# A gated scan block on one core: the order of loads and of all engines' work ahead of the loop

## The chip, the core and the metric

The kernel runs on one core of a Trainium2 chip. A core has five engines that work side by side and meet through semaphores: TensorE (PE in the profile; its weight loads are PEld), VectorE (DVE), ScalarE (ACT), GpSimd (POOL) and SyncE (SP), which here issues every transfer. Matrix products go to PSUM; GpSimd works on SBUF alone. The metric is the device time of one execution in microseconds, the median of several runs.

## What is computed

The reference, cut to the part that sets the work (128 sequences of 128 tokens, 512 model channels, 1024 inner channels, 16 states):

```python
xr, gate = jnp.split(x @ W_in.T, 2, axis=-1)
xr = xr + t_emb[:, None, :]
xc = silu(conv(xr, W_conv, 4 taps, per channel, causal) + b_conv)
xn = (xc - mu) / jnp.sqrt(var + 1e-05) * ln_g + ln_b
Bm, Cm, dt = jnp.split(xn @ W_xproj.T, 3, axis=-1)
dt = jnp.tanh(dt @ W_dt.T + b_dt) * 0.01
Ad = 1.0 + dt * -jnp.tanh(A_log)
Bd = Bm * jnp.minimum(jnp.linalg.norm(xn, axis=-1, keepdims=True), 1.0)
h = jnp.clip(h * ad[:, :, None] + bd[:, :, None] * xt[:, None, :], -10.0, 10.0)   # scan over tokens
yt = jnp.einsum('bd,bdh->bh', ct, h)
return x + (y + D * xn) * silu(gate) @ W_out.T
```

## The kernel before

The tokens are cut into 64 chunks of 256, and a chunk into two tiles of 128. A loop over 4 sets of sequences with 16 chunks each does both tiles of a chunk in its body. In tile T the scan of T runs (VectorE's `update` on products that TensorE spreads), while the products, convolution, normalisation and coefficients of tile T + 1 are prepared. So all of this has to be done once ahead of the loop, for tile 0, and the input products of the next chunk's first half as well. The change touches that part alone.

Every engine has its own program, written out by hand, and the order of lines is the order of work on that engine. The parts ahead of the loop:

- SyncE (L255 to L325): twelve small loads that count into `loaded` (among them `te`, the conditioning, `wc` and `bc`, the convolution's weights and bias), then `win` (2 MB, the input weights), the tokens `xt` of chunk 0 (512 KB), then late loads: `w_out` (2 MB, staged in `st`) and three rows of 512 KB. The gate's weights (2 MB) are staged in the same place, once `wo_lo` has been split off.
- TensorE (L467 to L502): products that fold the small projections into `wxg`, `s1` and `s2` (L468, L474, L476); four groups of input products (`input_blocks`, first0 to first3; 16 matmuls each in the trace, one group for 256 of the 1024 channels); the turn of the convolved tile (`turn_xc`), its projection (`project_bcd`), two groups for the next chunk (xrA.1 and xrB.1), the turn of the coefficients (`turn_coefs`, `turn_wd`) and a group into `py` (L499) with the zero state of a tile before the first.
- ScalarE (L687 to L713): `start_last` and `scale_last` (the convolution's values from before the chunk), `scale_taps` (it reads one group out of PSUM, times each tap's weight), `wo_hi`, `silu_tile`, `copy_xc`, squares, `normalise`, `high_part`, `wg_hi`, `tanh_dt`, `expand`, `high_coefs`, `copy_coefs`.
- GpSimd (L832 to L846): `start_set` (the bias `cterm` from `te`, `wsum` and `bc`), `convolve` (three adds of taps and one of the bias for each group), the statistics, `affine`, `skip_term`, `low_part`, `norm`.
- VectorE (L973 to L1019): the folding of the projections, clears of many tiles, `wo_lo`, `projections`, `decays`, `input_coefs`, `low_coefs`, `limits`, `wg_lo`.

Input products, turns and projections pass through two PSUM banks, `wb0` and `wb1`. The tables `BEFORE` and `BODY` list the uses of each in order; a use waits until the engine that reads the use before it has counted `bank_free`. A use that moves in a program has to move in the table too.

Of the kernel before, what the change touches and what calls it, by code (L numbers as in the profile page):

```python
# [54 lines left out]
BEFORE = {b: [f"first{b}", f"first{b + 2}"] + [f"{u}.1" for u in HALVES[b] if u not in ("ou", "ga0", "ga1")]  # L55
          for b in HALVES}
# [16 lines left out]
def build(nc, xT, xtok, temb, w_in, w_conv, b_conv, ln_g, ln_b, g_rows, b_rows, d_rows, w_x, w_x3,  # L73
          w_dt, b_dt, a_log, w_out, ident, mask, out):
    with ExitStack() as ctx:  # L75
# [6 lines left out]
        def sem(name):  # L82
            return ctx.enter_context(nc.semaphore(name))
# [71 lines left out]

        loaded = sem("loaded")
        win_loaded = sem("win_loaded")
# [61 lines left out]
        def state(t, g):  # L219

            return st[:, 4 * (t % 2) + g, :] if g < 2 else st[:, g, :]
# [15 lines left out]
        def read_out(name, c):  # L237

            bank, before = bank_use(name, c)
            return bank_free[bank], before + 1  # L240
# [5 lines left out]
        LOADS = 12  # L246
# [5 lines left out]
        def _(sp):  # L252
            for dst, src in ((idn, ident), (wx3, w_x3), (wdt, w_dt), (wc, w_conv), (bc, b_conv), (gcol, ln_g),
                             (bcol, ln_b), (wxg[:, :, 0:NPROJ], w_x), (s2, b_dt), (a2, a_log), (msk, mask), (te, temb[0])):
                sp.dma_start(dst[:], src).then_inc(loaded, 16)  # L255
            sp.dma_start(win[:], w_in[:, :, 0:DI]).then_inc(win_loaded, 16)

            def load_chunk(f, c):

                if c is not None:  # L260
                    sp.wait_ge(*read_out("xrB.0", c))
                sp.dma_start(xt[:], xT[f]).then_inc(xt_loaded, 16)
# [50 lines left out]
            load_chunk(0, None)  # L313
            for dst, src in ((st[:, 0:4, :].rearrange("p a b -> p (a b)").rearrange("p (k x) -> p k x", k=KI), w_out),
                             (grow, g_rows), (brow, b_rows), (drow, d_rows)):
                sp.dma_start(dst[:], src).then_inc(late_loaded, 16)
            sp.wait_ge(setup_raw, 2)
            sp.dma_start(stage_g, w_in[:, :, DI:2 * DI]).then_inc(wg_loaded, 16)
            sp.wait_ge(*read_out("first3", None))
            load_chunk(1, None)  # L320
            load_temb(1)
# [28 lines left out]
        def _(pe):  # L350
            def input_blocks(name, q, part, f, c):

                bank, _ = bank_use(name, c)
                if part == 0:
                    pe.wait_ge(*vacant(name, c))
                    if q in (0, 2):
                        pe.wait_ge(xt_loaded, 16 * f + 16)
                blk = 2 * q + part
                for kd in range(KD):
                    mm = nc.tensor.matmul(wb[bank][:, part * CH:(part + 1) * CH], win[:, kd, blk * P:(blk + 1) * P],  # L360
                                          xt[:, kd, :], start=(kd == 0), stop=(kd == KD - 1))
                if part == 1:
                    mm.then_inc(bank_ready[bank], 1)
# [101 lines left out]

            pe.wait_ge(loaded, 16 * LOADS)
# [4 lines left out]

# [7 lines left out]

            pe.wait_ge(win_loaded, 16)  # L480
            for q in range(4):
                for part in range(2):
                    input_blocks(f"first{q}", q, part, 0, None)
            pe.wait_ge(setup_v, SETUP_V)
            turn_xc(0, 0, 0, 1, None)
# [3 lines left out]
            for part in range(2):  # L489
                input_blocks("xrA.1", 0, part, 1, None)  # L490
            for part in range(2):
                input_blocks("xrB.1", 1, part, 1, None)
            turn_coefs(0, 1, None)
            turn_wd(0, 1, None)

            pe.wait_ge(clip_done, CLIP0)
            for h in range(2):
                for g in range(NG):
                    nc.tensor.matmul(py[g * BSET:(g + 1) * BSET, h * HALF:(h + 1) * HALF], lhc[1][:, g, 0, :],  # L499
                                     state(1, g)[:, h * HALF:(h + 1) * HALF], start=True, stop=False,  # L500
                                     tile_position=(0, g * BSET))
# [51 lines left out]
        def _(act):  # L553
# [132 lines left out]

            act.wait_ge(loaded, 16 * LOADS)  # L687
            nc.scalar.activation(a2[:], a2[:], ACT.Tanh).then_inc(setup_a, 1)
            for q in range(4):
                start_last(q, 0)  # L690
                scale_last(q, 0)
                scale_taps(f"first{q}", q, 0, None)
# [6 lines left out]
            square_deviations(0, 0)  # L699
            normalise(0, 0)  # L700
            square(0, 0)
            high_part(0, 0)
            act.wait_ge(wg_loaded, 16)
            nc.scalar.activation(wg_hi[:].rearrange("p k x -> p (k x)"), stage_g.rearrange("p a b -> p (a b)"), ACT.Copy).then_inc(wg_parts, 1)
            silu_tile(1, 0, 1, None)
            scale_last(0, 1)
            scale_taps("xrA.1", 0, 1, None)
# [3 lines left out]
            scale_taps("xrB.1", 1, 1, None)  # L711
            high_coefs(0, 1, None)
            copy_coefs(0, 0, 1, None)  # L713
            with act.Fori(0, SETS) as s:
# [42 lines left out]
        def _(pool):  # L757
# [73 lines left out]

            pool.wait_ge(loaded, 16 * LOADS)  # L832
            pool.wait_ge(setup_v, SETUP_V)
# [4 lines left out]
            pool.wait_ge(late_loaded, 16 * LATE_LOADS)  # L838
            mean(0, 1, None)
            inverse_std(0)  # L840
            affine(0, 0)
            skip_term(0, 0, 1, None)
            low_part(0, 0)
            norm(0)
# [32 lines left out]
        def _(dve):  # L877
# [94 lines left out]

            dve.wait_ge(loaded, 16 * LOADS)  # L973
            nc.vector.memset(st[:, 4, 0:P], 1.0)
# [9 lines left out]
            nc.vector.tensor_tensor(wxg[:, :, 0:NPROJ], raw, gcol[:].unsqueeze(2).to_broadcast([P, KI, NPROJ]), ALU.mult).then_inc(setup_v, 1)  # L984
            dve.wait_ge(setup_t, 2)
            nc.vector.tensor_copy(s1[:], px[1][:, 0:NPROJ])
            nc.vector.tensor_tensor(s2[:], px[1][:, HALF:HALF + NPROJ], s2[:], ALU.add)
            dve.wait_ge(setup_a, 1)
            nc.vector.tensor_scalar(a2[:], a2[:], -0.01, None, ALU.mult)
            nc.vector.tensor_reduce(wsum[:], wc[:], AX_X, ALU.add)  # L990
            nc.vector.memset(st[:, 4:6, :], 0.0)
            nc.vector.memset(expo[:, 0:1], -0.5)
            nc.vector.memset(expo[:, 1:2], 0.5)
            nc.vector.memset(expo[:, 2:3], -1.0 / DI)
            nc.vector.memset(dx[1][:], 0.0)
            nc.vector.memset(sg[:], 0.0)
            nc.vector.memset(py[:], 0.0)
            nc.vector.memset(wd[:].bitcast(F32), 0.0)
            nc.vector.memset(stack[:].bitcast(F32), 0.0)
            nc.vector.memset(pcar[:], 1.0)  # L1000
            nc.vector.memset(zero[:], 0.0)
            nc.vector.memset(lhc[0][:], 0.0)
            nc.vector.memset(lhc[1][:], 0.0).then_inc(setup_v, 1)
# [113 lines left out]
```

## Time and profile before

| what | value |
|---|---|
| median of 3 runs | 4888.41 us (4887.89 to 4890.87) |
| the profiled execution | 4890.35 us |
| its span | 4888.5 us |
| PE busy | 4757.0 us (97%) |
| POOL busy | 3267.4 us (67%) |
| DVE busy | 3631.4 us (74%) |
| ACT busy | 2955.7 us (60%) |

The span reaches from the first to the last instruction in the profile. Busy is the time in which an engine had at least one instruction under way. The shares are means over the whole run; ahead of the loop, which begins at about 105 us, they are others, so that stretch is read from its timeline. In the trace one matmul of the program stands as two.

### The profile page before, as it was taken

What the parts mean: (1) busy time and instruction counts of PE and PEld (TensorE: products, weight loads), DVE (VectorE), ACT (ScalarE), POOL (GpSimd) and SP (SyncE); (2) the same over time, 40 slices, a digit from 0 to 9 for tenths busy, and PEclk for the clock granted to TensorE, in tenths of its full rate; (3) what the DMA queues carried; (4) which work ended last, traced back from release to release, by engine and by line L of the source; (5) the groups of instructions that cost most, each with busy time, mean ns of one, the idle gap of its engine ahead of it and who ended that gap; (6) DMA issues with size and microseconds to landing.
All of it is one profiled execution on the core that took longest, in us unless ns stands there. A gap on an engine that the chain in (4) does not pass through costs nothing. (4 is left out here: it accounts for less than half of the span.)

```text
span 4888.5 us, 93741 instructions
## 1 busy us (share of the span) xinstructions
PE 4757.0 (97%) x27759; PEld 2961.4 (61%) x27759; DVE 3631.4 (74%) x4913; ACT 2955.7 (60%) x7734; POOL 3267.4 (67%) x2739
## 2 busy tenths in 40 slices
PE   5999999999999999999999999999999999999999
PEld 4666666666666666666666666666666666666665
DVE  2777777777777777777777777777777777777776
ACT  5656655665665566566556656655665665566565
POOL 4666666666666666666666666666666666666666
PEclk7999999999999999999999999999999999999999
DMA  2121112212212211211122122122112211211221
GB/s 96 67 81 67 67 70 76 69 62 82 71 62 75 76 64 67 80 68 67 69 78 69 62 82 71 62 74 76 64 67 79 70 67 68 78 69 62 82 71 63
DMA packets 192412, 348.00 MB, mean 71 GB/s; under 512 B 33280, under 2 KB 99840, under 8 KB 192272
## 3 DMA queue, kind: packets, MB, share of 16 engines
q1 hardware_dynamic: 192400, 347.86, 20.3%
q8 instruction: 5, 0.08, 0.0%
q14 instruction: 7, 0.06, 0.0%
HBM read 111.01 MB, written 33.82 MB: 30 GB/s over the span
## 5 line engine op out<-in xcount | busy, mean ns | idle before, releaser
L955 DVE CUSTOM_DVE_ANT_0 st<-px,st,lim 128x1024 f32<-128x1024 f32 x2032 | 2635.9, 1339 | 744.3 <-PE px L427 487.3
L773 POOL TENSOR_TENSOR tap<-tap,later 128x512 f32<-128x512 f32 x786 | 1023.4, 1302 | 52.1 <-ACT later L593 10.8
L360 PE MATMUL wb<-xt,win 128*128 128x256 f32 x4192 | 996.7, 386 | 14.0 <-ACT later L593 12.5
L441 PE MATMUL py<-st,lhc 128*32 128x512 f32 x8208 | 986.9, 598 | 1.7 <-DVE yt_lo L970 1.7
L360 PEld LDWEIGHTS wb<-xt,win 128*128 128x128 f32 x4192 | 769.8, 191 | 151.7 <-issue 48.3
L427 PE MATMUL px<-stack,cf 32*128 32x512 f32 x4096 | 749.6, 443 | 61.9 <-DVE st L955 47.2
L593 ACT ACTIVATE later<-wb,wc 128x256 f32<-128x256 f32 x1572 | 646.3, 502 | 0.0
L427 PEld LDWEIGHTS px<-stack,cf 32*128 32x128 f32 x4096 | 302.9, 183 | 411.2 <-DVE st L955 246.1
L441 PEld LDWEIGHTS py<-st,lhc 128*32 128x32 f32 x8208 | 214.0, 109 | 497.3 <-issue 491.6
L782 POOL TENSOR_TENSOR nmean<-sums 128x1 f32<-128x1 f32 x129 | 24.9, 193 | 721.5 <-ACT xn L609 721.5
L798 POOL TENSOR_TENSOR xn<-xn,grow 128x1024 f32<-128x1024 f32 x129 | 307.3, 2382 | 294.8 <-ACT xn L620 294.8
L394 PE MATMUL wb<-wg_hi,xg_hi 128*128 128x512 f32 x1024 | 441.9, 432 | 1.6
L460 PE MATMUL wb<-wo_hi,yt_hi 128*128 128x512 f32 x1032 | 439.3, 426 | 1.6 <-DVE yt_lo L970 1.6
L574 ACT ACTIVATE later<-last,wc 128x32 f32<-128x32 f32 (+2 forms) x1572 | 419.5, 380 | 6.6 <-POOL tap L777 4.4
L819 POOL TENSOR_TENSOR xn<-xn,xhi 128x1024 f32<-128x1024 f32 x129 | 309.7, 2401 | 165.5 <-ACT xhi L664 165.3
L394 PE MATMUL wb<-wg_hi,xg_lo 128*128 128x512 f32 x1024 | 405.7, 396 | 0.0
L460 PE MATMUL wb<-wo_hi,yt_lo 128*128 128x512 f32 x1032 | 405.1, 393 | 0.0
L394 PE MATMUL wb<-wg_lo,xg_hi 128*128 128x512 f32 x1024 | 404.9, 395 | 0.0
L460 PE MATMUL wb<-wo_lo,yt_hi 128*128 128x512 f32 x1032 | 404.1, 392 | 0.0
L653 ACT ACTIVATE sg<-wb 128x512 f32<-128x512 f32 x256 | 151.6, 592 | 388.4 <-PE wb L394 388.4
L685 ACT ACTIVATE cf<-wb 128x512 fp32r<-128x512 f32 x129 | 77.4, 600 | 505.6 <-PE wb L413 505.6
L460 PEld LDWEIGHTS wb<-wo_hi,yt_hi 128*128 128x128 f32 x1032 | 193.7, 188 | 246.9 <-issue 216.6
(106 smaller groups left out, 7029.0 us busy)
## 6 DMA issues: line engine op xcount, KB each, us to landing
stack<-xhi SPq DMA_DIRECT2D x1032, 128.0 KB, 2.0
stack<-xn SPq DMA_DIRECT2D x516, 128.0 KB, 2.0
xt<-in_xT SPq DMA_DIRECT2D x66, 512.0 KB, 4.0
res<-in_xtok SPq DMA_DIRECT2D x129, 256.0 KB, 2.6
out<-res SPq DMA_DIRECT2D x129, 256.0 KB, 2.3
sg<-in_xT SPq DMA_DIRECT2D x128, 256.0 KB, 3.0
win<-in_w_in SPq DMA_DIRECT2D x1, 2048.0 KB, 7.9
st<-in_w_out SPq DMA_DIRECT2D x1, 2048.0 KB, 12.8
```

Of the source, the lines that this page charges most:

```text
L360: mm = nc.tensor.matmul(wb[bank][:, part * CH:(part + 1) * CH], win[:, kd, blk * P:(blk + 1) * P], xt[:, kd, :], start=(kd == 0), stop=(kd ...
L394: mm = nc.tensor.matmul(wb[bank][:], a[:, kd, :], b[:, kd, cols], start=(kd == 0 and a is xg_hi and b is wg_hi), stop=(kd == KD - 1 and a ...
L427: mm = nc.tensor.matmul(px[i][:, h * HALF:(h + 1) * HALF], cf[p][rows, t, :], stack[rows, t, h * HALF:(h + 1) * HALF], start=True, stop=Tr ...
L441: mm = nc.tensor.matmul(py[g * BSET:(g + 1) * BSET, h * HALF:(h + 1) * HALF], lhc[p][:, g, t, :], state(t, g)[:, h * HALF:(h + 1) * HALF], ...
L460: mm = nc.tensor.matmul(wb[bank][:], a[:, blk, :], b[:, blk, :], start=(blk == 0 and b is wo_hi and a is yt_hi), stop=(blk == KI - 1 and a ...
L574: ins = nc.scalar.activation(later[q % 2][tap - 1][:, part, :, 0:tap], last[:, blk, :, TAPS - 1 - tap:], ACT.Copy, scale=wc[:, blk, TAPS - ...
L593: ins = nc.scalar.activation(dst.rearrange("p n (j t) -> p n j t", j=TPC), src[:, part, :, :, :], ACT.Copy, scale=wc[:, blk, TAPS - 1 - ta ...
L653: nc.scalar.activation(sg[:, h * HALF:(h + 1) * HALF], wb[bank][:], ACT.Silu)\
L773: nc.gpsimd.tensor_tensor(acc, acc, later[q % 2][tap - 1][:, :, :, 0:n].rearrange("p k n x -> p (k n) x"), ALU.add)\
L798: nc.gpsimd.tensor_tensor(xn[p][:], xn[p][:], grow[:], ALU.mult).then_inc(aff_step, 1)
L819: nc.gpsimd.tensor_tensor(xn[p][:], xn[p][:], xhi[:].bitcast(F32), ALU.subtract).then_inc(lo_done, 1)
L955: nc.vector._custom_dve(ADD_SAT, out=state(t, g), in0=px[i % 2][:], in1=before, s0=lim[p][:, 0, col:col + 1], s1=lim[p][:, 1, col:col + 1] ...
```

## The change

No computation is taken out. Seven things move, and two semaphores come in:

- SyncE issues the tokens first, then the first half of `win` by columns, `te`, `wc` and `bc` (these three count into the new `first_loaded`), the second half of `win`, and the nine other small loads (`loaded`). The next tokens and `te` are loaded as soon as the products of first3 are done and ahead of the gate's weights. Before, they came behind these and waited until first3 had been read out.
- TensorE does first0 and first1, then the first of the folding products, first2 and first3, and then the two others. The group into `py` stands ahead of the first turn, and reads the cleared `dx1` in place of the state. `turn_coefs` comes between xrA.1 and xrB.1. xrB.1 uses bank 0 instead of bank 1.
- ScalarE starts all four quarters' values early; the `tanh` of `a2` follows the second taps. The second tile's SiLU comes ahead of `normalise`, the taps of xrA.1 ahead of `square`, `wg_hi` behind `expand`, and the taps of xrB.1 behind `copy_coefs`.
- GpSimd waits for `first_loaded` and the new `wsum_done` instead of all loads and all clears; the wait for `setup_v` stands ahead of `mean`. `norm` comes ahead of `low_part`.
- VectorE clears most tiles first, without waiting for a load, then sums `wc`. Only `st[4:6]` and `dx1` are cleared at the end.

On TensorE, from its first instruction to the loop, before (`win` and `xt` are input weights and tokens, `wxg` the projection's weights, `xct` the convolved tile, `sg` holds the coefficients to be turned, `idn` is the identity):

```order
L468 MATMUL px<-wdt,dx 128x16 x8
L474 MATMUL px<-wxg,st 128x48 x8
L476 MATMUL px<-dx,st 128x48 x8
L360 MATMUL wb<-xt,win 128x256 x32
L372 MATMUL wb<-idn,xct 128x128 x8
L381 MATMUL wb<-wxg,xct 128x48 x8
L360 MATMUL wb<-xt,win 128x256 x16
L405 MATMUL wb<-idn,sg 128x128 x3
L413 MATMUL wb<-idn,wd 128x128 x4
L499 MATMUL py<-st,lhc 32x512 x8
```

and the same place in the changed kernel:

```order
L365 MATMUL wb<-xt,win 128x256 x16
L478 MATMUL px<-wdt,dx 128x16 x8
L365 MATMUL wb<-xt,win 128x256 x16
L486 MATMUL px<-wxg,st 128x48 x8
L488 MATMUL px<-dx,st 128x48 x8
L494 MATMUL py<-dx,lhc 32x512 x8
L377 MATMUL wb<-idn,xct 128x128 x8
L386 MATMUL wb<-wxg,xct 128x48 x8
L365 MATMUL wb<-xt,win 128x256 x8
L410 MATMUL wb<-idn,sg 128x128 x3
L365 MATMUL wb<-xt,win 128x256 x8
L418 MATMUL wb<-idn,wd 128x128 x4
```

The input products moved to the front with one folding group between them, the group into `py` from the end to the middle, and the turn of the coefficients between the next chunk's two groups.

On ScalarE, from the square of the deviations on, before (`q` and `sg` hold the projections and their expansion; `xhi` takes squares, then the high part):

```order
L616 ACTIVATE xhi,ssq<-xn,nmean 128x1024
L620 ACTIVATE xn<-xn,nmr,rstd 128x1024
L660 ACTIVATE xhi,nsq<-xn 128x1024
L664 ACTIVATE xhi<-xn 128x1024
L704 ACTIVATE wg_hi<-st 128x4096
L602 ACTIVATE xct<-tap 128x1024
```

and in the changed kernel:

```order
L621 ACTIVATE xhi,ssq<-xn,nmean 128x1024
L607 ACTIVATE xct<-tap 128x1024
L625 ACTIVATE xn<-xn,nmr,rstd 128x1024
L579 ACTIVATE later_1<-last,wc 128x32
...
L665 ACTIVATE xhi,nsq<-xn 128x1024
L669 ACTIVATE xhi<-xn 128x1024
L630 ACTIVATE q<-q 128x16
```

The SiLU (`xct`) moved ahead of `normalise`, the start values and taps of xrA.1 (in part left out here) ahead of the square, and `wg_hi` is no longer between the high part and the tanh of `q`.

The diff, cut to its core:

```diff
-BEFORE = {b: [f"first{b}", f"first{b + 2}"] + [f"{u}.1" for u in HALVES[b] if u not in ("ou", "ga0", "ga1")]
-          for b in HALVES}
+BEFORE = {0: ["first0", "first2", "tr0.1", "xp.1", "xrB.1"],
+          1: ["first1", "first3", "tr1.1", "xrA.1", "sm.1", "wt.1"]}
...
             load_chunk(0, None)
+            sp.dma_start(win[:, :, 0:HALF], w_in[:, :, 0:HALF]).then_inc(win_loaded, 16)
+            for dst, src in ((te, temb[0]), (wc, w_conv), (bc, b_conv)):
+                sp.dma_start(dst[:], src).then_inc(first_loaded, 16)
+            sp.dma_start(win[:, :, HALF:DI], w_in[:, :, HALF:DI]).then_inc(win_loaded, 16)
+            for dst, src in ((wx3, w_x3), (wdt, w_dt), (bcol, ln_b), (gcol, ln_g), (wxg[:, :, 0:NPROJ], w_x),
+                             (idn, ident), (s2, b_dt), (a2, a_log), (msk, mask)):
+                sp.dma_start(dst[:], src).then_inc(loaded, 16)
...
+            sp.wait_ge(*filled("first3", None))
+            load_chunk(1, None)
+            load_temb(1)
             sp.wait_ge(setup_raw, 2)
             sp.dma_start(stage_g, w_in[:, :, DI:2 * DI]).then_inc(wg_loaded, 16)
-            sp.wait_ge(*read_out("first3", None))
-            load_chunk(1, None)
-            load_temb(1)
...
+            for q in range(2):
+                for part in range(2):
+                    if q == 0 and part == 0:
+                        pe.wait_ge(win_loaded, 32)
+                    input_blocks(f"first{q}", q, part, 0, None)
             pe.wait_ge(loaded, 16 * LOADS)
...
+            for h in range(2):
+                for g in range(NG):
+                    nc.tensor.matmul(py[g * BSET:(g + 1) * BSET, h * HALF:(h + 1) * HALF], lhc[1][:, g, 0, :],
+                                     dx[1][:, h * HALF:(h + 1) * HALF], start=True, stop=False,
...
             for part in range(2):
                 input_blocks("xrA.1", 0, part, 1, None)
+            turn_coefs(0, 1, None)
             for part in range(2):
                 input_blocks("xrB.1", 1, part, 1, None)
-            turn_coefs(0, 1, None)
             turn_wd(0, 1, None)
...
+            act.wait_ge(first_loaded, 16 * FIRST_LOADS)
+            start_last(0, 0)
+            scale_last(0, 0)
+            start_last(1, 0)
+            scale_last(1, 0)
+            start_last(2, 0)
+            start_last(3, 0)
+            scale_taps("first0", 0, 0, None)
+            scale_taps("first1", 1, 0, None)
...
             square_deviations(0, 0)
+            silu_tile(1, 0, 1, None)
             normalise(0, 0)
+            scale_last(0, 1)
+            scale_taps("xrA.1", 0, 1, None)
             square(0, 0)
             high_part(0, 0)
...
             tanh_dt(0, 1, None)
             expand(0)
             scale_last(1, 1)
-            scale_taps("xrB.1", 1, 1, None)
+            act.wait_ge(wg_loaded, 16)
+            nc.scalar.activation(wg_hi[:].rearrange("p k x -> p (k x)"), stage_g.rearrange("p a b -> p (a b)"), ACT.Copy).then_inc(wg_parts, 1)
             high_coefs(0, 1, None)
             copy_coefs(0, 0, 1, None)
+            scale_taps("xrB.1", 1, 1, None)
...
-            pool.wait_ge(loaded, 16 * LOADS)
-            pool.wait_ge(setup_v, SETUP_V)
+            pool.wait_ge(first_loaded, 16 * FIRST_LOADS)
+            pool.wait_ge(wsum_done, 1)
             start_set(0)
...
+            dve.wait_ge(first_loaded, 16 * FIRST_LOADS)
+            nc.vector.tensor_reduce(wsum[:], wc[:], AX_X, ALU.add).then_inc(wsum_done, 1)
             dve.wait_ge(loaded, 16 * LOADS)
...
             nc.vector.memset(st[:, 4:6, :], 0.0)
...
+            nc.vector.memset(dx[1][:], 0.0).then_inc(setup_v, 1)
             dve.wait_ge(setup_v, SETUP_V)
```

## Rows read from the trace of the kernel before

**Rows 1.** Windows ahead of the loop and from it on: window, length, busy time (count).

```profile
core 0: us, PE busy (x) PEld busy (x) DVE busy (x) ACT busy (x) POOL busy (x), PEclk, DMA share, GB/s
0.00:105.07 105.07, 48.81 (x192) 39.05 (x193) 24.87 (x42) 51.81 (x131) 45.26 (x41) 0.74 0.29 109
105.07:4888.00 4782.93, 4708.18 (x27572) 2922.39 (x27568) 3606.49 (x4871) 2903.85 (x7603) 3222.10 (x2698) 1.00 0.20 70
```

**Rows 2.** Timeline, VectorE: start, duration, engine, line; first two chunks' reads and the last.

```profile
108.46 1.22 DVE L961 TENSOR_TENSOR dx<-py,dx 128x1024 f32<-128x1024 f32 x1
...
182.80 1.21 DVE L961 TENSOR_TENSOR dx<-py,dx 128x1024 f32<-128x1024 f32 x1
...
4869.41 1.22 DVE L961 TENSOR_TENSOR dx<-py,dx 128x1024 f32<-128x1024 f32 x1 [1.82 <-PE py L441]
```

**Rows 3.** DMA issues ahead of the loop: count, size, us from issue to landing.

```profile
win<-in_w_in SPq DMA_DIRECT2D x1, 2048.0 KB, 7.9
st<-in_w_out SPq DMA_DIRECT2D x1, 2048.0 KB, 12.8
```

**Rows 4.** Timeline ahead of the first SiLU; brackets: idle before, and what ended it.

```profile
0.73 0.39 SPq L255 DMA_DIRECT2D idn<-in_ident  x1
...
20.02 12.11 PE L360 MATMUL wb<-xt,win 128*128 128x256 f32 x48
...
21.10 1.76 DVE L991 MEMSET st<- 128x2048 f32 x1 [0.38 <-issue]
...
25.09 0.33 ACT L587 ACTIVATE last<-wb 128x192 f32<-128x192 f32 x1 [14.57 <-PE wb L360]
...
27.10 1.25 ACT L593 ACTIVATE later<-wb,wc 128x256 f32<-128x256 f32 x3
...
32.27 0.61 POOL L760 TENSOR_TENSOR cterm<-te,wsum 128x256 f32<-128x256 f32 x1 [31.84 <-DVE lhc L1003]
...
38.57 3.80 POOL L773 TENSOR_TENSOR tap<-tap,later 128x512 f32<-128x512 f32 x3
...
42.45 1.07 POOL L777 TENSOR_TENSOR tap<-tap,cterm 128x512 f32<-128x512 f32 x1
...
48.88 3.67 ACT L694 ACTIVATE wo_hi<-st 128x4096 fp32r<-128x4096 f32 x1
...
52.58 4.65 DVE L1008 TENSOR_TENSOR wo_lo<-st,wo_hi 128x4096 fp32r<-128x4096 f32 x1 [20.46 <-ACT wo_hi L694]
53.03 5.13 POOL L777 TENSOR_TENSOR tap<-tap,cterm 128x512 f32<-128x512 f32 x1
...
58.19 1.06 ACT L602 ACTIVATE xct<-tap 128x1024 f32<-128x1024 f32 x1 [4.34 <-POOL tap L777]
```

**Rows 5.** Timeline from the first SiLU to the loop.

```profile
61.32 3.65 PE L381 MATMUL wb<-wxg,xct 128*128 128x48 f32 x16
...
65.25 1.24 ACT L620 ACTIVATE xn<-xn,nmr,rstd 128x1024 f32<-128x1024 f32 x1 [1.31 <-POOL nmr L794]
...
71.37 1.06 ACT L660 ACTIVATE xhi<-xn 128x1024 f32<-128x1024 f32 x1 [4.88 <-POOL xn L800]
...
73.51 3.60 ACT L704 ACTIVATE wg_hi<-st 128x4096 fp32r<-128x4096 f32 x1
...
82.93 6.01 PE L360 MATMUL wb<-xt,win 128*128 128x256 f32 x16 [10.74 <-ACT later L593]
...
83.33 1.91 ACT L640 ACTIVATE sg<-q,msk 128x48 f32<-128x48 f32 x8
...
85.15 1.57 ACT L574 ACTIVATE later<-last,wc 128x32 f32<-128x32 f32 x6
...
95.46 0.40 ACT L678 ACTIVATE wd<-wb 128x256 fp32r<-128x256 f32 x1 [3.23 <-DVE wb L923]
...
97.31 4.41 DVE L1017 TENSOR_TENSOR wg_lo<-st,wg_hi 128x4096 fp32r<-128x4096 f32 x1
...
101.83 3.31 PE L499 MATMUL py<-st,lhc 128*32 128x512 f32 x16 [4.38 <-DVEq L1019]
```

**Rows 6.** Window at the products into `py`: length, PE busy, granted clock, DMA share, GB/s.

```profile
101.80:102.80 1.00, 0.97 (x8) 0.50 0.00 0
```

More of the change, by code:

```diff
@@ L154, in build @@
         wb = [psum(f"wb{p}", [P, HALF]) for p in range(2)]
+        first_loaded = sem("first_loaded")
         loaded = sem("loaded")
+        wsum_done = sem("wsum_done")
         win_loaded = sem("win_loaded")
@@ L244, in half_before @@
             return 1 - j, c - 1 if j == 0 else c
-        LOADS = 12
+        FIRST_LOADS = 3
+        LOADS = 9
         LATE_LOADS = 4
@@ L252, in _ @@
         def _(sp):
[L253 to L256, printed above, removed]
             def load_chunk(f, c):
@@ L470, in _ @@
             mm.then_inc(setup_t, 1)
+            for q in range(2, 4):
+                for part in range(2):
+                    input_blocks(f"first{q}", q, part, 0, None)
             pe.wait_ge(setup_v, 3)
@@ L478, in _ @@
             mm.then_inc(setup_t, 1)
[L480 to L483, printed above, removed]
             pe.wait_ge(setup_v, SETUP_V)
+            for h in range(2):
+                for g in range(NG):
+                    nc.tensor.matmul(py[g * BSET:(g + 1) * BSET, h * HALF:(h + 1) * HALF], lhc[1][:, g, 0, :],
+                                     dx[1][:, h * HALF:(h + 1) * HALF], start=True, stop=False,
+                                     tile_position=(0, g * BSET))
             turn_xc(0, 0, 0, 1, None)
@@ L490, in _ @@
                 input_blocks("xrA.1", 0, part, 1, None)
+            turn_coefs(0, 1, None)
             for part in range(2):
                 input_blocks("xrB.1", 1, part, 1, None)
-            turn_coefs(0, 1, None)
             turn_wd(0, 1, None)
[L496 to L501, printed above, removed]
             pe.wait_ge(wg_parts, 2)
@@ L685, in copy_coefs @@
                 nc.scalar.activation(cf[p][:].rearrange("p t x -> p (t x)"), wb[bank][:], ACT.Copy).then_inc(bank_free[bank], 1)
+            act.wait_ge(first_loaded, 16 * FIRST_LOADS)
[7 more added lines that the diff above has]
+            scale_taps("first1", 1, 0, None)
             act.wait_ge(loaded, 16 * LOADS)
             nc.scalar.activation(a2[:], a2[:], ACT.Tanh).then_inc(setup_a, 1)
-            for q in range(4):
-                start_last(q, 0)
+            for q in range(2, 4):
                 scale_last(q, 0)
@@ L699, in _ @@
             square_deviations(0, 0)
+            silu_tile(1, 0, 1, None)
             normalise(0, 0)
+            scale_last(0, 1)
+            scale_taps("xrA.1", 0, 1, None)
             square(0, 0)
             high_part(0, 0)
[L703 to L707, printed above, removed]
             tanh_dt(0, 1, None)
@@ L838, in _ @@
             pool.wait_ge(late_loaded, 16 * LATE_LOADS)
+            pool.wait_ge(setup_v, SETUP_V)
             mean(0, 1, None)
@@ L842, in _ @@
             skip_term(0, 0, 1, None)
+            norm(0)
             low_part(0, 0)
-            norm(0)
             convolve("xrA.1", 0, 1, None)
@@ L971, in low_yg @@
                     .then_inc(yt_low, 1)
+            nc.vector.memset(expo[:, 0:1], -0.5)
+            nc.vector.memset(expo[:, 1:2], 0.5)
+            nc.vector.memset(expo[:, 2:3], -1.0 / DI)
+            nc.vector.memset(sg[:], 0.0)
+            nc.vector.memset(py[:], 0.0)
+            nc.vector.memset(wd[:].bitcast(F32), 0.0)
+            nc.vector.memset(pcar[:], 1.0)
+            nc.vector.memset(zero[:], 0.0)
+            nc.vector.memset(lhc[0][:], 0.0)
+            nc.vector.memset(lhc[1][:], 0.0)
+            nc.vector.memset(stack[:].bitcast(F32), 0.0)
+            nc.vector.memset(st[:, 4, 0:P], 1.0)
+            dve.wait_ge(first_loaded, 16 * FIRST_LOADS)
+            nc.vector.tensor_reduce(wsum[:], wc[:], AX_X, ALU.add).then_inc(wsum_done, 1)
             dve.wait_ge(loaded, 16 * LOADS)
-            nc.vector.memset(st[:, 4, 0:P], 1.0)
             nc.vector.tensor_copy(st[:, 5, :].rearrange("p (k x) -> p k x", k=KI), bcol[:].unsqueeze(2).to_broadcast([P, KI, P]))\
@@ L984, in _ @@
             nc.vector.tensor_tensor(wxg[:, :, 0:NPROJ], raw, gcol[:].unsqueeze(2).to_broadcast([P, KI, NPROJ]), ALU.mult).then_inc(setup_v, 1)
+            dve.wait_ge(setup_a, 1)
+            nc.vector.tensor_scalar(a2[:], a2[:], -0.01, None, ALU.mult)
             dve.wait_ge(setup_t, 2)
@@ L987, in _ @@
             nc.vector.tensor_tensor(s2[:], px[1][:, HALF:HALF + NPROJ], s2[:], ALU.add)
-            dve.wait_ge(setup_a, 1)
-            nc.vector.tensor_scalar(a2[:], a2[:], -0.01, None, ALU.mult)
-            nc.vector.tensor_reduce(wsum[:], wc[:], AX_X, ALU.add)
             nc.vector.memset(st[:, 4:6, :], 0.0)
[L992 to L1003, printed above, removed]
+            nc.vector.memset(dx[1][:], 0.0).then_inc(setup_v, 1)
             dve.wait_ge(setup_v, SETUP_V)
```

## The prediction

> **What bounds the kernel now.** I read the windows of the whole run first, then the loop's period, then the timeline ahead of the loop, engine by engine. The windows split the run in two: up to 105.07 us nothing of the loop runs, and TensorE is busy for 48.81 of 105.07 us; from there it is busy for 4708.18 of 4782.93 us, at full granted clock [rows 1]. The loop is TensorE's and the edit doesn't touch it: its read of the scan's result begins at 108.46, 182.80 and, 64 chunks on, 4869.41 us [rows 2], so the first chunk takes 74.34 us and the mean one 74.39. The loop is in its steady rhythm from the start, and the start is what can be won: a loop that begins x us earlier ends x us earlier.
>
> The front, up to the first SiLU at 58.19 us, is a chain that hops between engines [rows 4]. The weights `win` are issued behind twelve small loads and take 7.9 us [rows 3]; the input products begin at 20.02, behind three products for the projection weights. ScalarE begins the taps at 25.09 and needs 3.27 us for one quarter (25.09 to 27.10 + 1.25). GpSimd stands idle for 31.84 us, until VectorE has cleared everything, and only then (32.27) prepares the bias and adds the taps: three adds and a last one, 38.57 to 43.52, so 4.95 us a quarter. The fourth quarter's last add takes 5.13 instead of 1.07 us: VectorE's subtraction for `wo_lo` (52.58, 4.65 us) began 0.45 us ahead of it, and the add ends 0.93 us after that subtraction's end.
>
> The back, from 58.19 to the loop's first product at 105.07 (46.88 us; the windows [rows 1] meet there), is mostly ScalarE in order [rows 5]: normalise 65.25, square 71.37, `wg_hi` 73.51 to 77.11, taps, `expand` to 85.24, taps again, `high_coefs` 95.46; then VectorE's `wg_lo` 97.31 to 101.72, and 3.31 us of products into `py` ahead of the loop.
>
> **Part by part: the front.** The token load is now the first issue (0.73 us [rows 4]) and `win` comes in two halves behind it. TensorE's first wait asks for both halves, so splitting alone frees nothing. 2708 KB lie up to the second half (512 of tokens, 2048 of `win`, 148 of three small loads). The bounds come from the row of `win`: 7.9 us if the rest hides, 10.4 if time goes by bytes (7.9 x 2708/2048); so the products begin at 8.6 to 11.2 us. I take T0 = 10.2, near the upper end, as five issues stand in one queue.
>
> First quarter: a group of 16 products takes 6.01 us where TensorE comes from a long wait [rows 5]; I take 5.9, ready at T0 + 6. Taps to T0 + 9.3. GpSimd's bias is ready long before, since its wait is now on VectorE's column sum behind the early clears, all beside the loads. If that cover were gone, two operations of 0.61 us would show. From T0 + 9.3 GpSimd adds four quarters back to back, 4 x 4.95 = 19.8, to T0 + 29.1. ScalarE's waits fit under it: its four tap groups need 13.1 us and its start values 1.6 each, and it ends the fourth at about T0 + 24.1, as GpSimd ends the third.
>
> Does `wo_lo` still collide? ScalarE's `wo_hi` (3.67) ends at T0 + 27.8. VectorE also has to be free: TensorE does the two weight products only behind the fourth input group, which ends at about T0 + 17.5. They take 3.65 each at half clock (the projection at 61.32, the same shape [rows 5]), less at full clock, to which the input blocks should have brought it; then 3.5 us of copies and two clears (the longer is 1.76 [rows 4]). That frees VectorE at T0 + 25.3 at full clock or T0 + 28.3 at half clock. The fourth last add starts at T0 + 28.0. I take full clock: `wo_lo` goes first at T0 + 27.9, the add waits, and the front ends at T0 + 33.4 = 43.6 instead of 58.19. That is 14.6 us won. In the other case it ends at T0 + 29.1, and 4.3 us more are won.
>
> In the trace the two engines take turns by whole instructions (5.13 us against 1.07 [rows 4]). The Trainium skill, "SBUF — State Buffer", section "Who interferes with whom", says the same: whichever of VectorE and GpSimd starts first holds the shared port pair for its whole instruction and the other blocks. By that rule alone a start of `wo_lo` that slips behind the add costs the front nothing; that is the second case above.
>
> **Part by part: the back,** with S for the SiLU's start. The second half's SiLU (1.06 [rows 4]) now stands ahead of normalise on ScalarE and waits for the projection, whose products end at S + 6.8 (64.97). So normalise starts at S + 7.9 instead of S + 7.1, and the affine adds on GpSimd behind it end at S + 14.0 instead of S + 13.2: a new cost of 0.8. Under these adds ScalarE does the next chunk's start values (1.57 [rows 5]) and taps. The next tokens no longer come late, since their load waits for the fourth input group and not for the taps. But TensorE begins these 16 products behind the projection, at half clock, and needs 5.7 to 6.0 us, so they are ready at S + 12.7 and the taps end at S + 16.0. Square, behind them, starts at S + 16.0 instead of S + 14.0: another 2.0 us, or nothing if the clock has risen by then.
>
> From square, 2.1 us to both parts' end (71.37 to 73.51), then `tanh_dt` and `expand` without `wg_hi`, a SiLU and taps between: S + 20.4. Start values 1.6, `wg_hi` 3.60: S + 25.6. Its load is issued when `wo_lo` ends, before S, and lands some 8 us later (7.9 for as many bytes [rows 3]); cover 15 us. VectorE's decays (over by 95.46 before) lie under `wg_hi`. `high_coefs`, `low_coefs`, limits: 1.4; `wg_lo` at S + 27.0, 4.41 us, ends S + 31.4. TensorE's second product group (xrB) stands ahead of `turn_wd`, and copying the coefficients ends at S + 28.8, under `wg_lo`. The last taps (to S + 32.1) are first needed some 2 us into the loop. Loop entry, 0.6 us, was hidden under the `py` products and now shows: S + 32.0, against 46.88. That is 14.9 us won.
>
> **What is given back.** The 3.31 us of products into `py` moved to where TensorE waits anyway (behind the clears, before the SiLU ends). But they also brought the clock up: they ran at 0.50 [rows 6], and the loop after them at 1.00 [rows 1]. Now the loop follows a wait of 3 to 4 us. By the 3.31 us, about half of which would do at twice the clock, the loop's first microseconds at half clock cost some 1.5 us; the bounds are 0 and 3. GpSimd ends the xrB adds at S + 37.0, about when the loop first wants it (4.6 us in); I allow 0.5.
>
> The Trainium skill, "TensorE: Matmul & The Clock Gate", Part 1, states that the half rate is the default and that activity lifts it, which speaks against this one move. The trace agrees in kind: 0.50 at 101.8 after the wait. By the rule the 1.5 us are paid, without it they are 0; the sum differs by 1.5 us.
>
> **The sum.** 14.6 + 14.9 - 1.5 - 0.5 = 27.5 us. The profiled execution took 4890.35 us, 1.85 over its span of 4888.5 and 1.9 over the median of 4888.41. It would take 4862.9; carried to the median, 4860.9. I forecast 4861.
>
> **Rivals.**
> (1) `wo_lo` comes after the last add: 27.5 + 4.3 = 31.8, 4856.6 us. For it: the margin is 0.1 to 0.5 us at half clock. Against: TensorE comes straight from dense blocks.
> (2) The loads don't come in order: `win` shares with the 2 MB and three 512 KB loads queued behind. Against: `win` took 7.9 us and the equal 2048 KB issued behind it 12.8 [rows 3], as in-order service would have it. If T0 were 20, as the products' start is now, the front would end at 53.4 and the win be 17.7: 4871 us.
> (3) The back's waits take the place of those removed: TensorE's blocks and ScalarE's taps, now ahead of square and of `turn_wd`, each stall by a group (6.0 + 3.3), and T0 is late too. 27.5 - 9.3 - 9.8 = 8.4: 4880, within 0.2%.
> (4) Slower: GpSimd enters the loop behind its time and a tile's last add (1.07) stays in TensorE's way in each of 128 tiles: 137 - 27 = 110 us, 4998. It decides from 0.21 us a tile. For it: GpSimd is the last to be ready. Against: it is busy for 3222.10 of 4782.93 us in the loop, so it catches up within a few tiles, and the order within the loop stays.
> That the change doesn't do what it says is excluded by the order, but for rival 2.
>
> **How the numbers follow.** Forecast 0.61, (1) 0.22, (2) 0.09, (3) 0.05, (4) 0.03. The bound for "same", 0.2% (9.8 us), is about what a measurement of this kernel can tell from no change. The forecast's terms span 23 to 31 us: T0 from 8.6 to 11.2, square's wait 0 to 2, the clock 0 to 3, GpSimd's lateness 0 to 1.5. With (1) at its fastest, 37 us, the low end is 4851; (2) makes the high end 4872. Left out: (3), (4) and the slowest of (2). Faster 0.92, same 0.05, slower 0.03.
>
> **What would show it.** The first input product at 8.6 to 11.2 us; four add groups on GpSimd without a gap from about 19.5; the last add stretched to about 5 us, beside `wo_lo`; the SiLU at 43 to 44 us; square right behind taps; `wg_lo` as the last wait ahead of the loop; the loop's first product at 75 to 77 us at half clock; the period unchanged at 74.4 us a chunk. It is wrong if the first products start past 14 us, if ScalarE idles over 3 us behind the SiLU for more than the projection, or if the period moves by over 0.1 us.

## The result, and the profile after

The changed kernel takes 4866.52 us (median of 6 runs, 4865.56 to 4867.49) against 4890.68 us of the kernel before beside it (6 runs, 4887.89 to 4890.94). The ratio is 0.9952, with a 95% interval of 0.9942 to 0.9963: 24.2 us won. The forecast was 4861 us (4851 to 4872), and 27.5 us won.

The first view of the profile after is the windows ahead of the loop and from it on; columns as in [rows 1]. The profiled execution took 4867.29 us, its span is 4865.4 us.

```profile
0.00:78.75 78.75, 44.34 (x192) 35.43 (x192) 25.35 (x42) 51.58 (x131) 40.86 (x38) 0.80 0.41 145
78.75:4865.00 4786.25, 4711.06 (x27568) 2923.56 (x27568) 3606.96 (x4871) 2904.00 (x7603) 3226.79 (x2702) 1.00 0.20 70
```

The stretch ahead of the loop is 26.32 us shorter, 78.75 for 105.07, with the same count of matmuls in it; the loop's is 3.3 us longer by its boundaries (the second window ends at the whole microsecond). Where these come from is seen on VectorE's reads that [rows 2] show for before:

```profile
83.04 1.23 DVE L975 TENSOR_TENSOR dx<-py,dx 128x1024 f32<-128x1024 f32 x1 [0.82 <-PE py L446]
...
158.14 1.21 DVE L975 TENSOR_TENSOR dx<-py,dx 128x1024 f32<-128x1024 f32 x1
...
4845.09 1.22 DVE L975 TENSOR_TENSOR dx<-py,dx 128x1024 f32<-128x1024 f32 x1 [1.82 <-PE py L446]
```

From the loop's first product to the first read it is 4.29 us instead of 3.39; the first chunk takes 75.10 us instead of 74.34; the 63 others 4686.95 instead of 4686.61. So 0.90 + 0.76 + 0.34 = 2.0 us of the 26.3 are given back, nearly all in the first chunk, and 24.3 are left at the last read (4869.41 - 4845.09). The loop's period didn't change: in the thirteen traces of this document the 63 later chunks take 4685.5 to 4687.0 us, so the 0.34 is within their spread.

Behind the last read this pair of traces loses another 1.2 us, 20.31 us to the end of the span for 19.09. That stretch takes 18.94 to 20.41 us in the thirteen traces, and 18.94 in a repeat of the changed kernel, so it is spread too; a time can stray by as much from it alone.

The front, timeline up to the first SiLU, answering [rows 4]:

```profile
10.90 0.61 POOL L773 TENSOR_TENSOR cterm<-te,wsum 128x256 f32<-128x256 f32 x1 [10.47 <-DVE wsum L1000]
...
13.05 9.70 PE L365 MATMUL wb<-xt,win 128*128 128x256 f32 x32 [13.05 <-DMA win<-in_w_in]
...
19.33 0.33 ACT L592 ACTIVATE last<-wb 128x192 f32<-128x192 f32 x1 [3.24 <-PE wb L365]
...
22.74 3.81 POOL L786 TENSOR_TENSOR tap<-tap,later 128x512 f32<-128x512 f32 x3 [10.53 <-ACT later L598]
...
41.33 4.66 DVE L1023 TENSOR_TENSOR wo_lo<-st,wo_hi 128x4096 fp32r<-128x4096 f32 x1 [2.51 <-ACT wo_hi L707]
...
41.78 5.13 POOL L790 TENSOR_TENSOR tap<-tap,cterm 128x512 f32<-128x512 f32 x1
...
46.95 1.06 ACT L607 ACTIVATE xct<-tap 128x1024 f32<-128x1024 f32 x1 [4.35 <-POOL tap L790]
```

The brackets tell the chain: products wait for `win` alone, GpSimd for taps, the SiLU for GpSimd. The bias is ready at 12.2 us, 10.5 us before GpSimd's first adds. The last add still takes 5.13 us, 0.45 us behind `wo_lo`, as before. The back, timeline from the SiLU (S = 46.95) into the loop, answering [rows 5]:

```profile
53.52 6.47 PE L365 MATMUL wb<-xt,win 128*128 128x256 f32 x16
...
54.78 1.23 ACT L625 ACTIVATE xn<-xn,nmr,rstd 128x1024 f32<-128x1024 f32 x1
...
63.11 1.11 ACT L665 ACTIVATE xhi<-xn 128x1024 f32<-128x1024 f32 x1
...
69.15 3.60 ACT L723 ACTIVATE wg_hi<-st 128x4096 fp32r<-128x4096 f32 x1
...
73.59 4.42 DVE L1032 TENSOR_TENSOR wg_lo<-st,wg_hi 128x4096 fp32r<-128x4096 f32 x1
...
78.75 0.73 PE L432 MATMUL px<-stack,cf 32*128 32x512 f32 x4 [4.01 <-DVEq L1034]
79.41 3.48 PE L446 MATMUL py<-st,lhc 128*32 128x512 f32 x16
```

Normalise starts at S + 7.8, square at S + 16.2, `wg_lo` at S + 26.6, the loop at S + 31.8. The 16 products into `py` in the loop's first tile take 3.48 us.

### The profile page after: what moved, and what is told of

It is laid out like the page before. It is cut to its first block and busy times, and to the rows that moved or that the text cites. A ratio compares the mean times of both kernels' runs of the same rounds, so it can differ in the third digit from the quotient of the medians.

```text
span 4865.4 us, 93550 instructions
## 1 busy us (share of the span) xinstructions
PE 4755.4 (98%) x27759; PEld 2959.0 (61%) x27759; DVE 3632.3 (75%) x4913; ACT 2955.6 (61%) x7734; POOL 3267.7 (67%) x2739
## 5 line engine op out<-in xcount | busy, mean ns | idle before, releaser
L365 PE MATMUL wb<-xt,win 128*128 128x256 f32 x4192 | 998.3, 387 | 13.1 <-DMA win<-in_w_in 13.1
L795 POOL TENSOR_TENSOR nmean<-sums 128x1 f32<-128x1 f32 x129 | 24.9, 193 | 710.9 <-ACT xn L614 710.9
```

## The experiments

Each ran beside the kernel before. "Won" is the difference of the two medians measured side by side. The changed kernel wins 24.2 us, and 24.1 in a repeat, while its own medians were 4866.5 and 4864.9. Experiments 1 to 4, 5 to 8 and 9 to 11 ran on three different chips, so absolute times are weak across these groups. A difference of 1 to 2 us between kernels is told by positions in a trace, and by times only in part.

**1. Products behind their own half of the weights.**

```diff
-            sp.dma_start(win[:, :, 0:HALF], w_in[:, :, 0:HALF]).then_inc(win_loaded, 16)
+            sp.dma_start(win[:, :, 0:HALF], w_in[:, :, 0:HALF]).then_inc(win_first, 16)
...
-                        pe.wait_ge(win_loaded, 32)
+                        pe.wait_ge(win_first, 16)
...
+            pe.wait_ge(win_loaded, 16)
             for q in range(2, 4):
```

> The changed kernel, but the two halves of the input weights count into semaphores of their own, and TensorE's first two groups, which read only the first half of the columns, wait for that half alone. Theory (the second half, landing at 13.0 us, sets the start of the whole front): the first half lands at about 10, the first group is read from 16.3 instead of 19.3 us (ScalarE's start values end at 16.1), GpSimd's four add groups move with it, the loop's first product stands at about 75.7 instead of 78.75, and the time is about 3 us under the changed kernel's 4866.5, near 4863.5. Rival (the front is set by something else, the folding products or the other small loads): the first group starts earlier, but GpSimd's adds move by less than 1 us and the time stays within 1 us of 4866.5.

Measured: 4863.48 us, 25.8 won. Its timeline:

```profile
9.25 9.20 PE L366 MATMUL wb<-xt,win 128*128 128x256 f32 x32 [9.25 <-DMA win<-in_w_in]
...
43.24 1.06 ACT L609 ACTIVATE xct<-tap 128x1024 f32<-128x1024 f32 x1 [4.37 <-POOL tap L792]
...
74.50 0.96 PE L433 MATMUL px<-stack,cf 32*128 32x512 f32 x4 [4.29 <-DVEq L1036]
```

A start 3.8 us earlier moves the SiLU by 3.7 and the loop by 4.25 (0.5 of it from the first two groups, 9.20 us for 9.70). The landing of the second half set the front; by the times the gain is 1.6 to 3.0 us.

**2. The weights in one transfer.**

```diff
-            sp.dma_start(win[:, :, 0:HALF], w_in[:, :, 0:HALF]).then_inc(win_loaded, 16)
+            sp.dma_start(win[:], w_in[:, :, 0:DI]).then_inc(win_loaded, 16)
...
-            sp.dma_start(win[:, :, HALF:DI], w_in[:, :, HALF:DI]).then_inc(win_loaded, 16)
...
-                        pe.wait_ge(win_loaded, 32)
+                        pe.wait_ge(win_loaded, 16)
```

> The changed kernel, but the input weights come in one transfer of 4 KB rows right behind the tokens, as before, with the three small loads behind it. Theory (rows of 2 KB are what slows the loads: 280 to 350 GB/s at 6 to 13 us, against 410 and more for the 4 KB rows behind them): the weights land at 10.5 to 11 us instead of 13.0, and the time is 2 to 2.5 us under 4866.5, near 4864.2. Rival (the queue's start, the tiny rows of the small loads or the issues themselves slow them): the first product still starts at 12.5 us or later and the time stays at 4866.

Measured: 4864.84 us, 24.5 won, not told apart from the changed kernel by time. Its DMA issues and its timeline have:

```profile
win<-in_w_in SPq DMA_DIRECT2D x1, 2048.0 KB, 10.2
```

```profile
11.51 9.81 PE L364 MATMUL wb<-xt,win 128*128 128x256 f32 x32 [11.51 <-DMA win<-in_w_in]
```

Windows of the changed kernel (length, granted clock, DMA share, GB/s), with halves in 2 KB rows landing up to 13 us, and last the longer rows that follow:

```profile
4.00:5.00 1.00, 1.00 0.76 188
...
7.00:8.00 1.00, 1.00 1.05 282
8.00:9.00 1.00, 1.00 1.02 305
...
15.00:16.00 1.00, 1.00 0.95 410
```

And of this experiment, with one transfer in 4 KB rows landing up to 11.5 us:

```profile
4.00:5.00 1.00, 1.00 0.97 373
...
8.00:9.00 1.00, 1.00 0.94 336
```

The DMA engines are busy at 282 and 305 GB/s as at 410. One transfer starts the products 1.5 us earlier, between the two expectations, and that is half of the 2.9 us by which the start was missed. Row length as its cause isn't shown: the edit also puts the three small loads behind the weights and takes one issue away. The rates overlap (375 GB/s from 9 to 10 us with halves, 309 with one transfer). And SyncE was at the issue of the second half from 3.84 to 5.77 us, while the DMA engines were less busy than with one transfer. Row length, small loads and slow issues were not tried apart, and the other half of the 2.9 us stays open as well.

**3. `wo_lo` behind GpSimd's adds.**

```diff
+            dve.wait_ge(conv_done, 4)
             dve.wait_ge(wo_rounded, 1)
```

> The changed kernel, but VectorE's subtraction for wo_lo waits until GpSimd has ended its fourth group of adds. Theory (the two engines take turns by whole instructions, and the last add's 5.13 us instead of 1.07 is this wait, on the path): the add takes 1.07 us, the first SiLU starts at about 42.9 instead of 46.95 us, the loop's first product at about 74.7, and the time is 4 us under 4866.5, near 4862.4. Rival (the wait is off the path, or comes back later: wo_lo, and with it the load of the gate's weights, ends 1 to 2 us later and holds up the back): the SiLU is earlier but the loop's start moves by less than 1 us.

Measured: 4862.18 us, 27.1 won. Its timeline:

```profile
40.75 1.07 POOL L790 TENSOR_TENSOR tap<-tap,cterm 128x512 f32<-128x512 f32 x1
...
41.86 1.06 ACT L607 ACTIVATE xct<-tap 128x1024 f32<-128x1024 f32 x1 [0.31 <-POOL tap L790]
...
73.40 0.73 PE L432 MATMUL px<-stack,cf 32*128 32x512 f32 x4 [4.15 <-DVEq L1035]
```

The add is back at 1.07 us, and the loop starts 5.35 us earlier; 4.06 are the add's, and 1.1 come from the first two groups of products (8.58 us here, 9.70 there, from the same start). The later `wo_lo` holds up nothing. That the engine which issues first keeps the shared ports for its whole instruction is what the Trainium skill, "SBUF — State Buffer", section "Who interferes with whom", states. The trace agrees, with 5.13 against 1.07 us.

**4 and 5. TensorE busy ahead of the loop.** The products into `py` behind `turn_wd`, once and twice:

```diff
             turn_wd(0, 1, None)
+            for again in range(2):
+                for h in range(2):
...
+                                         dx[1][:, h * HALF:(h + 1) * HALF], start=True, stop=again == 0,
```

> The changed kernel, but the products into py stand right behind the turn of wd, in TensorE's 4 us wait ahead of the loop, instead of ahead of the first turn. Theory (the loop's first products at half clock are what the loop's start gives back, 3.48 us for the first py group against 1.92 before): the loop's first product stays at 78.7 us, the first py group takes about 1.9 us, and the time is 1.5 us under 4866.5, near 4865.0, or up to 2.4 us under it if the first tile's other 0.8 us hang on the clock too. Rival (the clock isn't raised by these, or the products push the loop's start): the first py group still takes 3.4 us, or the loop starts later, and the time is 4866.5 or above.

> The changed kernel, but the products into py (on zeros) are done twice behind the turn of wd, in TensorE's wait ahead of the loop, and not ahead of the first turn. With one such group there (the run before) TensorE still waited for 2.4 us and the clock fell to half in the loop's first microseconds. Theory (the fall comes from the wait, and the loop's first products at half clock cost 1.5 us): two groups at full clock fill 73 to 77 us, the wait shrinks below 1 us, the loop's first py group takes 1.9 us instead of 3.5, and the time is about 1.5 us under the changed kernel's 4866.5, near 4865. Rival (these small products don't hold the clock): the first py group still takes 3.4 us and the time stays at 4866.

Measured: once 4865.94 us, 23.4 won; twice 4863.98, 24.9 won. Timeline of once, then of twice:

```profile
73.10 1.92 PE L504 MATMUL py<-dx,lhc 128*32 128x512 f32 x16
77.43 0.92 PE L432 MATMUL px<-stack,cf 32*128 32x512 f32 x4 [2.41 <-DVEq L1034]
78.28 3.37 PE L446 MATMUL py<-st,lhc 128*32 128x512 f32 x16
```

```profile
74.63 3.64 PE L505 MATMUL py<-dx,lhc 128*32 128x512 f32 x32
78.87 0.74 PE L432 MATMUL px<-stack,cf 32*128 32x512 f32 x4 [0.59 <-issue]
79.53 1.92 PE L446 MATMUL py<-st,lhc 128*32 128x512 f32 x16
```

And windows of the loop's start (length, PE busy, granted clock, DMA share, GB/s), first with a wait of 2.41 us:

```profile
77.00:78.00 1.00, 0.57 (x4) 0.91 0.00 0
78.00:79.00 1.00, 1.00 (x6) 0.50 0.00 0
```

then with one of 0.59 us:

```profile
79.00:80.00 1.00, 1.00 (x10) 1.00 0.00 0
```

Experiment 4's theory failed: the clock was at 1.00 already in the wait and fell behind it, when work had begun again. With the wait filled in experiment 5 it doesn't fall, and the `py` group takes 1.92 us: 1.56 us are the clock's price, as forecast. Experiment 5 has both twice the products and a shorter wait, so the two aren't told apart, and experiment 6 has a longer wait behind which the clock stays up. The Trainium skill, "TensorE: Matmul & The Clock Gate", Part 1, has the half rate as default and activity as what lifts it. The trace agrees in kind: 0.50 behind the wait of 2.41 us, 1.00 where it was filled.

**6. ScalarE's order in the back undone.**

```diff
-            silu_tile(1, 0, 1, None)
             normalise(0, 0)
-            scale_last(0, 1)
-            scale_taps("xrA.1", 0, 1, None)
             square(0, 0)
             high_part(0, 0)
+            silu_tile(1, 0, 1, None)
+            scale_last(0, 1)
+            scale_taps("xrA.1", 0, 1, None)
```

> The changed kernel, but ScalarE's order in the back as before: the second SiLU, the start values and the taps of xrA behind the high part again (wg_hi stays behind expand). Theory (this order hides 5.9 us of ScalarE's work under GpSimd's affine adds and gives 2.9 of them back, since square starts at S + 16.1 instead of S + 13.2): square starts 2.9 us earlier, but expand ends about 3 us later, and the time is 3 us over 4866.5, near 4869.5. Rival (the back is set by wg_hi and wg_lo or by TensorE, not by this order): the time stays within 1 us of 4866.5.

Measured: 4868.33 us, 20.5 won, 3.7 less than the change. Its timeline (S = 47.81), and a window of the loop's start (length, PE busy, granted clock, DMA share, GB/s):

```profile
61.02 1.06 ACT L665 ACTIVATE xhi<-xn 128x1024 f32<-128x1024 f32 x1 [4.88 <-POOL xn L813]
...
82.39 0.74 PE L432 MATMUL px<-stack,cf 32*128 32x512 f32 x4 [3.55 <-DVEq L1034]
83.05 1.92 PE L446 MATMUL py<-st,lhc 128*32 128x512 f32 x16
```

```profile
83.00:84.00 1.00, 1.00 (x14) 1.00 0.00 0
```

Square starts at S + 13.2, the loop at S + 34.6 instead of S + 31.8: 2.8 us, the 3 that the steps gave. But here the clock stayed at 1.00 behind a wait of 3.55 us, and the first products into `py` took 1.92 us. At the second chunk's first read only 1.5 us of the 2.8 are left (160.51, S + 112.7, against 158.14, S + 111.2, in the change). So the order's worth is 2.8 us up to the loop; the 3.7 of the times is more than the trace accounts for.

**7. The products into `py` last, as before.**

```diff
             turn_wd(0, 1, None)
+            pe.wait_ge(clip_done, CLIP0)
+            for h in range(2):
...
             pe.wait_ge(wg_parts, 2)
```

> The changed kernel, but the products into py stand right ahead of the loop behind wg_lo, as before. Theory (moving them saves 3.3 us less the 0.6 of loop entry that they hid, and gives back 1.5 to 1.7 us by the clock): the loop's first product comes 2.7 us later, the first py group takes 1.9 us, and the time is 0.5 to 1.2 us over 4866.5, near 4867.4. Rival (the move is worth its full 3.3 us and the clock costs nothing): 4869.8.

Measured: 4865.66 us, 23.2 won, 1.0 less than the change, though by absolute time 0.9 us faster. Its timeline (S = 46.64):

```profile
77.28 2.78 PE L505 MATMUL py<-dx,lhc 128*32 128x512 f32 x16 [3.68 <-DVEq L1035]
79.99 1.22 PE L432 MATMUL px<-stack,cf 32*128 32x512 f32 x4
81.14 2.13 PE L446 MATMUL py<-st,lhc 128*32 128x512 f32 x16
```

The loop starts at S + 33.35, 1.55 us later, and its `py` group takes 1.35 us less. At the second chunk's first read 0.6 us are left (158.44, S + 111.8). The rival's 3.3 us is excluded; this move alone was worth nothing that the times can tell.

**8. The clears alone, on the kernel before.** VectorE clears first, GpSimd waits for the sum of `wc`:

```diff
             pool.wait_ge(loaded, 16 * LOADS)
-            pool.wait_ge(setup_v, SETUP_V)
+            pool.wait_ge(wsum_done, 1)
             start_set(0)
```

> The kernel before with one part of the change: VectorE clears first and sums the convolution's weights right behind the loads, and GpSimd waits for that sum, not for all clears; loads and the order of the other engines stay as before. Theory (GpSimd's wait of 31.8 us is on the front's path from the first taps, read at 28.4, to 33.66): its first adds start at 28.5, the first SiLU at about 53.4 instead of 58.2, and the time is 5 us under the kernel before, near 4885.5. Rival (the adds wait for taps and start values anyway, so the lead is lost): the SiLU moves by less than 2 us and the time stays at 4889.

Measured: 4886.35 us (11 runs, 4885.07 to 4887.11) against 4888.86 (15 runs, 4887.78 to 4890.85), 2.5 won, half of what was expected; the ratio's interval, 0.9985 to 1.0003, just includes no change. Its timeline:

```profile
29.09 3.81 POOL L774 TENSOR_TENSOR tap<-tap,later 128x512 f32<-128x512 f32 x3 [18.09 <-ACT later L594]
...
34.52 3.82 POOL L774 TENSOR_TENSOR tap<-tap,later 128x512 f32<-128x512 f32 x3 [0.47 <-ACT later L594]
...
54.55 1.06 ACT L603 ACTIVATE xct<-tap 128x1024 f32<-128x1024 f32 x1 [4.33 <-POOL tap L778]
```

The adds start 4.6 us earlier, the SiLU only 3.6. GpSimd now waits half a microsecond for taps at each group, since ScalarE makes `start_last` between groups. The change also moves these ahead, and its GpSimd has no such waits. The loop starts 2.6 us earlier (102.50), as the back took 1.1 us longer in this trace.

**9. TensorE busy ahead of the first SiLU.** The same products four times where the change has them once:

```diff
+            for again in range(4):
+                for h in range(2):
...
+                                         dx[1][:, h * HALF:(h + 1) * HALF], start=True, stop=again < 3,
```

> The changed kernel, but the products into py (on zeros) are done four times ahead of the first turn, so that TensorE is busy until the first SiLU ends. Theory (the back's new waits, the second SiLU on the projection and square on the taps of xrA, come from TensorE's half clock): the turn, the projection and xrA run at full clock (1.1, 2.0 and 3.4 us instead of 1.94, 3.65 and 6.5), square starts at about S + 13.2 instead of S + 16.2, and the time is 2.9 us under the changed kernel, near 4863.6. Rival (the order itself costs these waits, whatever the clock): square stays at S + 16 and the time within 1 us of 4866.5.

Measured: 4864.93 us, 24.1 won. Its timeline (S = 47.35):

```profile
51.84 3.69 PE L365 MATMUL wb<-xt,win 128*128 128x256 f32 x16
...
59.89 1.06 ACT L666 ACTIVATE xhi<-xn 128x1024 f32<-128x1024 f32 x1
...
76.45 0.96 PE L432 MATMUL px<-stack,cf 32*128 32x512 f32 x4 [4.28 <-DVEq L1035]
```

xrA takes 3.69 us, square starts at S + 12.5 and the loop at S + 29.1, 2.7 us sooner than in the change and 2.2 sooner than in its repeat (S + 31.3). The back's new waits were the clock's. The times don't show it: in this trace the first groups took 9.86 us, and 8.69 in the repeat beside it, 1.2 us that hide part of it there. By the times this run is inconclusive.

**10 and 11. All together, and the changed kernel again.** Experiments 1 and 3, with two groups into `py` ahead of the first turn and two behind `turn_wd`; the other run has no edit.

> The changed kernel with what was found put together: first groups behind their own half of the weights, wo_lo behind GpSimd's fourth adds, two groups of products into py ahead of the first turn and two behind the turn of wd. If the gains add (3.0, 4.3, 2.0 and up to 2.9): the loop's first product at 67 to 69 us and the time near 4855. If one wait takes another's place (the load of the gate's weights, or wg_hi, comes last instead): 4858 to 4861.

> The changed kernel as it is, beside the two others on the same chip. It should repeat 4866.5, with the first input product at 13 to 14 us and the loop's first at 78 to 79; how far it strays bounds what the other runs can tell, 1 us by the spread so far.

Measured: together 4854.69 us (4853.06 to 4857.24), ratio to before 0.9927 (0.9914 to 0.9941), 34.3 won; the changed kernel again 4864.86 us, 24.1 won. Timeline of all together:

```profile
10.71 8.97 PE L366 MATMUL wb<-xt,win 128*128 128x256 f32 x32 [10.71 <-DMA win<-in_w_in]
...
17.23 0.33 ACT L601 ACTIVATE last<-wb 128x192 f32<-128x192 f32 x1
...
70.86 0.72 PE L433 MATMUL px<-stack,cf 32*128 32x512 f32 x4
71.51 1.92 PE L447 MATMUL py<-st,lhc 128*32 128x512 f32 x16
```

This version is 10.2 us faster than the changed kernel beside it. The gains add to within 2 us of the 12.2 expected. The loop's first product came at 70.86 us, not at 67 to 69: the first half landed at 10.71 us, 1.5 later than in experiment 1. And ScalarE, busy with start values up to 17.1 us, reads the first group with no idle ahead of it, so GpSimd's adds start 9.9 us behind the first products (20.63) instead of 8.6 in experiment 3. That is a new wait, of up to 1.3 us. The repeat strays 1.7 us by absolute time, more than the 1 us expected.

## Why the prediction was right or wrong

- **The loop unchanged, the start worth its time:** right. The period is the same; 26.3 us at the loop's first product become 24.3 at its last read.
- **T0, the first input products:** wrong, and the step that cost the most. Forecast 10.2 us, bounded at 8.6 to 11.2; measured 13.05, and 13.1 to 14.1 in the other runs with both halves and one wait. The bound scaled the row of `win` by bytes, as if two halves with three small loads between them cost what one transfer does, and let the five issues move T0 only within that bound; the issue of the second half ended at 5.77 us. The split as a whole is 1.5 of the 2.9 us (experiment 2); which part of it, and the rest, is open. With 0.5 us of the front more and 0.2 of the back less, this step makes up nearly the whole of the 3.3 us by which the win fell short of the forecast. The SiLU (46.95 for 43 to 44) and the loop's first product (78.75 for 75 to 77) missed their ranges by it; the time stayed within its own, which was made wide for rivals (1) and (2).
- **The front behind T0:** right in mechanism, 33.9 us for 33.4. GpSimd adds without gaps, `wo_lo` collides (shown by experiment 3). Of the 0.5, 0.2 is an add stretched to 1.27 us.
- **The back:** right, 31.8 us for 32.0, with the two new costs at their places (normalise S + 7.8 for 7.9, square S + 16.2 for 16.0). Experiment 6 shows the order's gain, and experiment 9 the clock as the reason for the delay.
- **What is given back:** 2.0 us, as forecast, but made up otherwise. From the loop's first product to the second chunk's first read it is 79.39 us, for 77.73 before and 77.76 in experiment 5, where the clock was held: about 1.6 are the clock, and 0.34 the spread of the later chunks. The 0.5 for a late GpSimd wasn't spent: its adds ended at 83.6, and then it waited 1.46 us for ScalarE. So the sum agrees in part by luck. The sign "at half clock" was off: the first products ran at 1.00, and the clock fell 0.9 us later. The row that the prediction gave for it, 0.50 at 101.8 [rows 6], showed no fall behind a wait: before that wait, at 97 to 99 us, the clock was at 0.50 already.
- **The account of the `py` products:** incomplete. They were counted as 3.3 us saved and 1.5 given back; experiment 7 shows the two and the loop's entry nearly cancel.
- **Rivals:** (1) didn't come about, and experiment 3 gives its price, 4.06 us of the forecast 4.3. (2) didn't come about at its price: T0 was 13.05 and not 20, and the 2 MB behind were issued at 11.28 us only. What part the small loads have in T0 is open. (3) and (4) are excluded.

## What to carry to other kernels

Where a loop is in its rhythm from the first pass, time won ahead of it arrives at the end but for what the entry gives back (26.3 us became 24.3 here), and the chain ahead is worth following wait by wait over all engines. Work that is moved away from the end of a chain can leave a wait behind which TensorE's clock falls, and the first products there pay (1.56 us here); filling the wait up to its end avoided that. Splitting a transfer helped only where the consumer waited for its own part: the first products began at 9.25 us so, at 11.51 with one transfer, and at 13.05 with two halves and one wait.

## What the runs showed of the hardware

Ahead of the loop, the granted clock fell from 1.00 to 0.50 behind eight waits of 2.41 to 4.29 us, 0.3 to 0.9 us into the work that followed (experiment 4: 0.91 in the first window, 0.50 in the next). It stayed at 1.00 behind one of 0.59 us (experiment 5), and also behind one of 3.55 us (experiment 6). So the length of the wait alone didn't decide it, and no run here tells what did.

The same 32 products at the start took 8.58 to 10.06 us in the eleven traces that have the front of the change (9.81 and 8.97 among the rows above); the next 32 took 7.17 us in each. About four of them stand in a microsecond at first and six or seven later, from 16 us in experiment 3 and from 20 in experiment 6. The profile's clock column reads 1.00 through all of this, so that a change of clock is behind it is read from the durations alone. This spread moves the start of the loop by over 1 us from run to run, as much as some of the effects asked for.

The DMA engines were as busy at 282 GB/s (share 1.05) as at 410 (0.95): their busy share didn't tell what they moved.
